# Cross attention with a ternary MLP: stages in a new order, VectorE's chains in pieces, and h transposed by DMA

## What was changed

Five things are done at once.

- The stage jobs stand in another order. `x`, `q` and the last two k jobs now come between `wo` and `xq`; `xq` moves from unit 19 to 23, so that it is twelve units behind `wo` instead of eight. `k0` moves to unit 1, `v2` to 35, `out0` to 39, `v3` to 45.
- The quantising chains of VectorE (`quantise_x`, `quantise_h`) are cut into pieces, and the pieces stand between the parts that empty `stage`.
- ScalarE's tanh stands one unit sooner in its program (behind the exponential of the unit before the gate's).
- The two transposes of h leave TensorE and `stage`: ScalarE issues a DMA transpose of each half, at units 38 and 49, each behind the completion of the one before. VectorE's copies out of PSUM fall away.
- `down` of a batch moves from unit 51 to unit 3 of the next iteration. For the last batch both transposes are issued one after the other behind the rounding of both halves.

```diff
@@ -77,13 +77,16 @@
 
 
 
-STAGE_AT = {"k0": 3, "out1": 5, "k1": 7, "o": 9, "wo": 11, "k2": 13, "k3": 15, "x": 17, "xq": 19, "gate0": 21,
-            "q": 23, "up0": 25, "v0": 27, "v1": 29, "bound": 31, "flag": 33, "out0": 35, "gate1": 37, "h0": 39,
-            "up1": 41, "v2": 43, "v3": 47, "h1": 49, "down": 51}
-MAXIMUM_AT = STAGE_AT["out0"]
+STAGE_AT = {"k0": 1, "down": 3, "out1": 5, "k1": 7, "o": 9, "wo": 11, "x": 13, "k2": 15, "q": 17, "k3": 19, "v0": 21,
+            "xq": 23, "gate0": 25, "up0": 27, "v1": 29, "bound": 31, "flag": 33, "v2": 35, "out0": 39,
+            "gate1": 41, "up1": 43, "v3": 45}
+
+TURN_AT = [38, 49]
+
+MAXIMUM_AT = STAGE_AT["v2"]
 STAGE_ORDER = sorted(STAGE_AT, key=STAGE_AT.get)
 
-MLP_ORDER = ["out1", "o", "wo", "xq", "down"]
+MLP_ORDER = ["late", "out1", "o", "wo", "xq", "down"]
 
 PREP_ORDER = ["x", "q", "bound", "flag"]
 
...
@@ -138,7 +141,7 @@
         k_first = score_banks[:len(CHUNKS)]
         v_first = [score_banks[4], score_banks[5], score_banks[0], score_banks[1]]
 
-        gate_last, up_last, hq_last = ([score_banks[2 * i + t] for t in range(TH)] for i in range(3))
+        gate_last, up_last = ([score_banks[2 * i + t] for t in range(TH)] for i in range(2))
 
 
 
...
@@ -498,16 +500,27 @@
                 act.wait_ge(gate_made, TH * f + (t + 1))
                 act.activation(gate_tanh[:, t, :], bank[:, :], ACT.Tanh, scale=gate_half[:, t:t + 1]).then_inc(tanh_ready, 1)
 
+            def turn_h(f, t):
+
+                act.wait_ge(hq_ready, TH * f + (t + 1))
+                act.wait_ge(h_turned, DMA * (TH * f + t))
+                act.dma_start_transpose(hq_t[:, t, :].rearrange("p (c q) -> p c q", q=P), h_q[:, t, :]).then_inc(h_turned, DMA)
+
             def iteration(b, par, mlp, prep):
                 for u in range(UNITS):
                     exp_unit(b, par, u)
+                    if mlp and u in TURN_AT:
+                        turn_h(b - 1, TURN_AT.index(u))
                     for t in range(TH):
-                        if mlp and u == STAGE_AT[f"gate{t}"]:
+
+                        if mlp and u == STAGE_AT[f"gate{t}"] - 1:
                             tanh_gate(b - 1, t, stage)
 
             batches(act, iteration)
             for t in range(TH):
                 tanh_gate(B - 1, t, gate_last[t])
+            for t in range(TH):
+                turn_h(B - 1, t)
 
 
         @block.tensor
...
@@ -683,17 +696,8 @@
                 bank = stage if use is not None else up_last[t]
                 pe.matmul(bank[:, :], xq_t[:, t * P:(t + 1) * P], w_tern[:, 1, :], start=True, stop=True).then_inc(up_made, 1)
 
-            def turn_hq(f, t, use):
-                pe.wait_ge(hq_ready, TH * f + (t + 1))
-                if use is not None:
-                    take_stage(use)
-                bank = stage_bf if use is not None else hq_last[t].bitcast(BF16)
-                for c in range(INNER // P):
-                    last = pe.transpose(bank[:, c * P:(c + 1) * P], h_q[:, t, c * P:(c + 1) * P], id16[:, :])
-                last.then_inc(hq_turned, 1)
-
             def make_down(f, use):
-                pe.wait_ge(hq_t_ready, TH * f + TH)
+                pe.wait_ge(h_turned, DMA * (TH * f + TH))
                 take_stage(use)
                 for t in range(TH):
                     for c in range(INNER // P):
...
@@ -727,7 +731,7 @@
                         if prep and u == STAGE_AT[f"k{i}"]:
                             make_k(n, i, stage_use(b, f"k{i}"))
                     if prep and u == MAXIMUM_AT:
-                        exact_maximum(n, 1 - par, stage_use(b, "out0"))
+                        exact_maximum(n, 1 - par, stage_use(b, "v2"))
                     for i in range(len(V_STEPS)):
                         if prep and u == STAGE_AT[f"v{i}"]:
                             make_v(n, i, stage_use(b, f"v{i}"))
...
@@ -743,6 +747,8 @@
                     if u == STAGE_AT["out0"]:
                         turn_out(b, 0, stage_use(b, "out0"))
 
+                    if b >= 2 and u == STAGE_AT["down"]:
+                        make_down(b - 2, stage_use(b, "down"))
                     if mlp and u == STAGE_AT["out1"]:
                         turn_out(f, 1, stage_use(b, "out1"))
                     if mlp and u == STAGE_AT["o"]:
...
@@ -758,11 +764,6 @@
                             make_gate(f, t, stage_use(b, f"gate{t}"))
                         if mlp and u == STAGE_AT[f"up{t}"]:
                             make_up(f, t, stage_use(b, f"up{t}"))
-                    for t in range(TH):
-                        if mlp and u == STAGE_AT[f"h{t}"]:
-                            turn_hq(f, t, stage_use(b, f"h{t}"))
-                    if mlp and u == STAGE_AT["down"]:
-                        make_down(f, stage_use(b, "down"))
                     if u % 2 == 1:
                         k = u // 2 - LAG
                         if k >= 0:
...
@@ -784,6 +785,7 @@
             pe.wait_ge(v_ready, len(V_STEPS))
 
             batches(pe, iteration)
+            make_down(B - 2, stage_use(B, "late"))
             for k in range(QUADS - LAG, QUADS):
                 values(B - 1, (B - 1) % 2, k)
             f = B - 1
...
@@ -877,11 +877,11 @@
                 dve.wait_ge(x_loaded, DMA * (n + 1))
                 moments_of(x_in, stats, moments, var_eps, var_ready)
 
-            def x_normal(n, par):
+            def x_bias(par):
+                dve.tensor_tensor(x_bo[:, par, :, :], x_in[:, :, :], bo_sb.unsqueeze(1).to_broadcast([P, TH, E]), ALU.add)
+
+            def x_normal(n):
                 dve.wait_ge(rstd_ready, n + 1)
-                if is_first(n):
-                    dve.wait_ge(consts_in, DMA)
-                dve.tensor_tensor(x_bo[:, par, :, :], x_in[:, :, :], bo_sb.unsqueeze(1).to_broadcast([P, TH, E]), ALU.add)
                 normalise(xn, x_in, moments, rstd).then_inc(xn_ready, 1)
 
             def take_x(n):
...
@@ -994,25 +994,33 @@
                 dve.reciprocal(scale[:, :], unit[:, :])
                 dve.drain()
 
-            def quantise_x(f):
-
+            def normalise_x(f):
                 dve.wait_ge(rstd2_ready, f + 1)
                 normalise(xn2, x2, moments2, rstd2)
+
+            def largest_x():
                 dve.drain()
                 dve.tensor_reduce(x_max[:, :], xn2[:, :, :], AX.X, ALU.max, apply_absolute_value=True)
+
+            def scale_x():
                 dve.drain()
                 scale_of(x_max, x_unit, x_scale)
                 dve.tensor_scalar(x_scale[:, :], x_scale[:, :], QMAX, None, ALU.mult)
                 dve.tensor_scalar(x_unit[:, :], x_unit[:, :], 1.0 / QMAX, None, ALU.mult)
-                dve.drain()
+
+            def round_x():
+                dve.drain()
+                for t in range(TH):
+                    dve.tensor_scalar(xn2[:, t, :], xn2[:, t, :], x_scale[:, t:t + 1], MAGIC, ALU.mult, ALU.add)
+                dve.drain()
+                dve.tensor_scalar(x_q[:, :, :], xn2[:, :, :], MAGIC, QMAX, ALU.subtract, ALU.min)
+                dve.drain().then_inc(xq_ready, 1)
+
+            def units_of_x():
                 dve.tensor_scalar(gate_half[:, :], x_unit[:, :], half_gate[:, 0:1], None, ALU.mult)
                 dve.tensor_scalar(up_unit[:, :], x_unit[:, :], w_mean[:, 1:2], None, ALU.mult)
-                for t in range(TH):
-                    dve.tensor_scalar(xn2[:, t, :], xn2[:, t, :], x_scale[:, t:t + 1], MAGIC, ALU.mult, ALU.add)
                 dve.drain()
                 dve.tensor_tensor(h_unit[:, :], gate_half[:, :], up_unit[:, :], ALU.mult)
-                dve.tensor_scalar(x_q[:, :, :], xn2[:, :, :], MAGIC, QMAX, ALU.subtract, ALU.min)
-                dve.drain().then_inc(xq_ready, 1)
 
             def take_xq(f):
                 dve.wait_ge(xq_turned, f + 1)
...
@@ -1034,10 +1042,13 @@
                 if bank is stage:
                     taken.then_inc(stage_free, 1)
 
-            def quantise_h(f, *halves):
+            def largest_h(*halves):
                 cols = slice(halves[0], halves[-1] + 1)
                 dve.drain()
                 dve.tensor_reduce(h_max[:, cols], hid[:, cols, :], AX.X, ALU.max, apply_absolute_value=True)
+
+            def scale_h(*halves):
+                cols = slice(halves[0], halves[-1] + 1)
                 dve.drain()
                 dve.tensor_tensor(h_max[:, cols], h_max[:, cols], h_unit[:, cols], ALU.mult)
                 dve.drain()
...
@@ -1045,19 +1056,15 @@
                 dve.scalar_tensor_tensor(out=h_scale[:, cols], in0=h_scale[:, cols], scalar=QMAX, in1=h_unit[:, cols],
                                          op0=ALU.mult, op1=ALU.mult)
                 dve.tensor_scalar(out_unit[:, cols], out_unit[:, cols], down_unit[:, 0:1], None, ALU.mult)
+
+            def round_h(*halves):
+                cols = slice(halves[0], halves[-1] + 1)
                 dve.drain()
                 for t in halves:
```

(154 more changed lines are left out.)

## What the kernel has to compute

```python
def _L0_xattn_ref(x, y, wq, bq, wk, bk, wv, bv, wo, bo):
    q = (x @ wq + bq).reshape(B, Sq, H, D).transpose(0, 2, 1, 3)
    k = (y @ wk + bk).reshape(B, -1, H, D).transpose(0, 2, 1, 3)
    v = (y @ wv + bv).reshape(B, -1, H, D).transpose(0, 2, 1, 3)
    scores = jnp.einsum('bhqd,bhkd->bhqk', q, k) / jnp.sqrt(jnp.asarray(D, x.dtype))
    attn = jax.nn.softmax(scores, axis=-1)
    out = jnp.einsum('bhqk,bhkd->bhqd', attn, v)
    return out.transpose(0, 2, 1, 3).reshape(B, Sq, E) @ wo + bo
...
def _act_quant(x):
    scale = 127.0 / jnp.clip(jnp.max(jnp.abs(x), axis=-1, keepdims=True), 1e-05)
    return jnp.clip(jnp.round(x * scale), -128.0, 127.0) / scale
...
def _bitlinear(x, w):                     # w rounded to -1, 0, 1 times its mean size
    return jnp.einsum('bsi,oi->bso', _act_quant(x), _weight_quant(w))
...
    x = x + _L0_xattn_ref(_layernorm(x, axis=-1), ctx_768, ...)
    gate = jax.nn.silu(_bitlinear(_layernorm(x), w_gate))
    up = _bitlinear(_layernorm(x), w_up)
    return x + _bitlinear(gate * up, w_down)
```

## Baseline

| | |
|---|---|
| median of 3 runs | 1040.23 us (1037.97 to 1042.26) |
| the profiled execution, its own time | 1041.66 us |
| its span in the profile | 1039.7 us |
| TensorE matmuls busy | 897.6 us, 86% |
| ScalarE busy | 814.8 us, 78% |
| VectorE busy | 526.7 us, 51% |
| GpSimd busy | 186.2 us, 18% |
| mean granted TensorE clock | 0.95 of full speed |

### One profiled run, no edit

The page is one execution under the profiler, slowest core; times in us unless marked ns, Lnnn a source line. Parts: engine busy times, 40 slices in busy tenths (PEclk is TensorE's granted clock), DMA queues, the critical chain, the costliest instruction groups (busy, mean ns, idle before and its releaser), DMA issues.

```text
span 1039.7 us, 20862 instructions
## 1 busy us (share of the span) xinstructions
PE 897.6 (86%) x7946; PEld 324.3 (31%) x7946; DVE 526.7 (51%) x1698; ACT 814.8 (78%) x884; POOL 186.2 (18%) x220
## 2 busy tenths in 40 slices
PE   5498898898989989898898889989898898989992
PEld 4133233332323323232333323333332333323221
DVE  6253555545456454555545455554645645455335
ACT  3398788787877878788887978878787887878990
POOL 0221303021030301303021030302103021130000
PEclk8599999998999999899999989999999999999995
DMA  5985644719264381744629264461825538173000
GB/s 109 170 126 103 115 74 76 107 51 132 55 102 67 75 117 46 121 71 74 105 56 127 55 110 61 95 106 50 125 63 87 82 72 122 44 117 51 7 6 6
DMA packets 83220, 86.72 MB, mean 83 GB/s; under 512 B 9267, under 2 KB 79508, under 8 KB 83092
## 3 DMA queue, kind: packets, MB, share of 16 engines
q1 hardware_dynamic: 81574, 84.73, 48.2%
q0 software_dynamic: 1536, 0.54, 0.3%
HBM read 60.04 MB, written 25.18 MB: 82 GB/s over the span
## 4 chain that ended last, share of the span: by engine, by line
PE 62%; DVE 14%; issue 10%; ACT 6%; DMA 4%; DVEq 2%; SPq 1%; POOL 0%; POOLq 0%
PE acc L632 29%; PE scores L616 15%; PE stage L529 5%; PE stage L538 5%; ACT probs L494 5%; DMA k_scratch<-k_parts 2%; DVE xn L872 2%; PE stage L645 2%; DVE gate_act L1025 2%; DVE k L813 1%; DVE x_scale L1005 1%; ACT gate_tanh L499 1%; DMA y_t<-ctx_t 1%; DVE k_parts L815 1%; DVE acc_sb L960 1%
## 5 line engine op out<-in xcount | busy, mean ns | idle before, releaser
L494 ACT ACTIVATE probs<-scores 128x1024 f32<-128x1024 f32 (+1 forms) x832 | 790.5, 1031 | 186.6 <-PE scores L616 186.4
L632 PE MATMUL acc<-probs,v_ones 128*18 128x512 f32 (+1 forms) x3328 | 451.4, 615 | 0.5
L616 PE MATMUL scores<-q_rows,k_rows 50*128 50x256 bf16 (+1 forms) x3328 | 264.9, 278 | 16.7 <-DMA q_rows<-s_scratch 13.2
L616 PEld LDWEIGHTS scores<-q_rows,k_rows 50*128 50x128 bf16 (+1 forms) x3328 | 131.3, 97 | 398.2 <-ACT probs L494 314.0
L427 POOL TENSOR_TENSOR rstd<-var_eps,minus_half 128x2 f32<-128x2 f32 x32 | 23.9, 748 | 391.5 <-DVE var_eps L868 391.5
L813 DVE TENSOR_SCALAR_CACHE_REDUCE k<-stage 128x512 f32<-128x512 f32 (+1 forms) x60 | 34.5, 576 | 110.5 <-PE stage L529 110.5
L632 PEld LDWEIGHTS acc<-probs,v_ones 128*18 128x18 f32 (+1 forms) x3328 | 56.3, 96 | 100.5 <-ACT probs L494 42.1
L437 POOL DMA_DIRECT2D s_scratch<-shift_parts x16 | 8.9, 558 | 349.0 <-DVE shift_parts L954 349.0
L857 DVE COPY v_ones<-stage 128x256 f32<-128x256 f32 (+1 forms) x120 | 39.3, 369 | 49.6 <-PE stage L538 45.9
L529 PE MATMUL stage<-y_t,kv_sb 97*128 97x512 f32 (+1 forms) x120 | 58.6, 571 | 0.9 <-DMA y_t<-ctx_t 0.9
L538 PE MATMUL stage<-kv_sb,y_t 97*128 97x128 f32 (+1 forms) x390 | 58.6, 289 | 0.0
(11 more groups left out here) (127 smaller groups left out, 650.8 us busy)
## 6 DMA issues: line engine op xcount, KB each, us to landing
k_rows<-k_scratch SPq DMA_DIRECT2D x192, 128.0 KB, 4.8
k_rows<-k_scratch SPq DMA_DIRECT2D x96, 144.2 KB, 5.7
k_scratch<-k_parts SPq DMA_DIRECT2D x32, 384.0 KB, 6.1
y_t<-ctx_t SPq DMA_DIRECT2D x15, 600.4 KB, 4.7
k_scratch<-k_parts SPq DMA_DIRECT2D x16, 432.8 KB, 6.7
q_rows<-q_scratch SPq DMA_DIRECT2D x96, 64.0 KB, 2.3
q_scratch<-q_parts SPq DMA_DIRECT2D x16, 192.0 KB, 6.9
x_in<-x SPq DMA_DIRECT2D x16, 128.0 KB, 4.6
```

The costliest lines, as they stand in the source:

```text
L494: act.activation(probs[0:n, probs_slot(par, u), :], scores[0:n, SLOTS[par][u], :], ACT.Exp, scale=SCORE_SCALE).then_inc(exped, 1)
L616: last = pe.matmul(scores[0:KEYS[t], SLOTS[par][u], a * BANK + i * SQ:a * BANK + (i + 1) * SQ], k_rows[rows, par, p, t * P:t * P + KEYS[t] ...
L632: last = pe.matmul(acc[32 * c:32 * c + VW, :], v_ones[0:n, par, t, g * STRIPS + c, :], pair, start=(t == 0), stop=(t == TILES - 1))
```

## Forecast, written ahead of the run

The prediction took TensorE's in-order queue to set the pace. About 91 us of waits, matmuls and half clock were to go and 21 us to be given back: 1040 - 91 + 21 = 970 us, range 942 to 1012.

## On the chip

The edit saved 4.4% of the run time.

The kernel after takes 992.8 us (median of 4 runs, 991.8 to 998.3) against 1039.7 us for the kernel before on the same chip. The ratio is 0.956, with a 95% interval of 0.952 to 0.960. It is 47 us faster; the forecast was 70 us.

The account below looks back on a forecast made before the run.

Parts of the forecast that it names:

- The h transposes leave TensorE, with 21.7 us of waits and 11.7 us of matmuls.: On TensorE, moving h's transposes to DMA was to remove 21.7 us of waits and 11.7 us of matmuls.
- Twelve units instead of eight, so nearly all of the 37.5 us before x_q go.: Before x_q's transposes on TensorE: twelve units from wo and a cut chain were to remove nearly all 37.5 us of waits.
- Half-clock stretches give 20 us more.: On TensorE, half-clock stretches after stops, about 3 us each in about half of 14 batches, were to give some 20 us.
- What was to be given back: Costs set against the gain: DMA waits at down, two serial transposes at the end and waits on ScalarE, 21 us.
- 14 us of waits for the DMA at `down`: At down in the next batch's unit 3, TensorE was to wait about 1 us a batch for the transposed half, 14 us.
- The end: At the kernel's end, two serial DMA transposes replacing TensorE's were to cost 4 us.
- The 3 us allowed for waits on ScalarE: As ScalarE's own idle time shrinks, waits on it were allowed 3 us.

## Looking back

### Why the direction was right and a third of the gain was missing

**The main cause of the 47 us: the gates leave the shared PSUM bank sooner.** A stage job of TensorE waits until the bank of the job before it is empty, and a gate's bank is emptied by VectorE only behind ScalarE's tanh. Before the change TensorE waited 21.7 us at the job behind gate1 and 10.1 us at the job behind gate0; after it, 10.6 us at both together. With the changed kernel's tanh put back behind the exponential of its own unit it took 1019.9 us instead of 992.8: that one line carries 27 of the 47 us in the new order, and 24.0 us of wait before `up` came back with it. It needs the rest around it. Alone in the old kernel it gave 10 us (1030.9 against 1041.1), because there VectorE worked through the whole h chain of the other half until 450.28 and took the gate at 450.40, though the tanh had ended at 449.48. Two things ended within 0.11 us of each other there before the change, tanh and chain, so moving either alone uncovers the other. The changed kernel moved both: at gate1 VectorE had stood idle for 3.22 us when it took the gate, 0.04 us after the tanh's end. Whether the pieces of the h chain or the new order freed it was not tried apart.

**"The h transposes leave TensorE, with 21.7 us of waits and 11.7 us of matmuls."** The forecast put those waits down to the quantising of h. The row said that they ended with the taking of the gate, and h was only the job that stood behind gate1. With the DMA transposes alone (and `down` moved to the next iteration for them), the old kernel took 1028.4 us: 12 us, not 33. With the changed kernel's h transposes put back on TensorE it took 1003.2 us: 37 of the 47 us are there without the DMA, and the DMA is worth the other 10.4 us. The waits did go in the kernel after, but mostly by the earlier tanh and the order, not by what the forecast named: that this term came out in size was luck.

**"Twelve units instead of eight, so nearly all of the 37.5 us before x_q go."** This is the step that failed. 26.1 us stayed, 1.83 us in nearly every batch. The distance was counted from wo, where the chain begins, and not from where its last pieces stand. The new order puts the scaling and the rounding behind the taking of the last k chunk and in front of the emptying of v0's bank, and TensorE needs both before x_q's transpose: the slack behind the last k chunk is two pairs of units, as before the change, not six. With the chain in one piece again, in front of the third k chunk, the kernel took 981.1 us and those waits were gone, at 1.3 us a batch before q and 4.7 us more before `up`. Only 3.1 us of waits were saved in all, and most of the 12 us came from the clock, which was 1.00 instead of 0.98 over 808 us. So x_q's chain, cut and placed as it was, costs 12 us against the whole chain ahead of the third k chunk; how much of that is the cutting and how much the place was not tried apart, and the place also takes the chain out of GpSimd's way.

**What made the last pieces too long is GpSimd.** Its third k split begins at the moment in which the last k chunk is copied, which is also when those pieces begin. The clip of x's largest values, two numbers on each partition, took 1.17 us beside it and the scaling of x 1.54 us, ending 0.02 and 0.28 us after GpSimd's instruction, and they took 0.17 and 0.48 us when GpSimd was made to start once x_q was ready. That one wait took the changed kernel from 992.8 to 965.4 us, and the kernel before from 1040.0 to 1007.6. The waits that went and did not come back elsewhere are some 14 us in each; the rest is clock (0.954 to 0.968 and 0.950 to 0.972 over the whole execution). In the kernel after each of the two began just behind a GpSimd subtraction, the clip 0.06 us and the scaling 0.02 us. In the kernel before, the normalising of x2 began 0.02 us behind one and took 1.53 us, against 0.60 us with GpSimd delayed. That kernel also shows an instruction that took no longer than usual: a reciprocal at 427.18 took its 0.17 us in the middle of a GpSimd subtraction (427.02 to 428.30), and only the scaling of two numbers behind it, begun at 427.42, lasted until 428.33, 0.91 us against 0.17 us with GpSimd delayed. Why the one is held up and not the other, no run shows.

**"Half-clock stretches give 20 us more."** They gave about 6. The granted clock fell to half behind stops of 2.65 us in 9 of 14 batches before, and behind stops of 1.83 us in 10 of 14 after: the eight value matmuls behind one take 1.91 us, against 1.05. A stretch at half lasted 3.4 us, three of those before 6.8 us, so that one cost at most 1.7 or 3.4 us where the forecast took 3. Over the whole executions the mean was 0.950 of full speed for 1039.7 us and 0.954 for 989.6 us, so what the clock withheld fell from about 52 to 46 us (an estimate, and an upper one, of what it gave back). The term hung on the x_q step and fell with it. With those stops gone (changed kernel, GpSimd delayed), or cut to 1.0 to 1.4 us (old kernel, GpSimd delayed), the clock was 1.00 from batch to batch.

**What was to be given back.** 14 us of waits for the DMA at `down` did not come: a transposed half lands in 2.8 us, and only the end waits. The end was right: from the end of h's rounding to `down`'s first matmul it was 1.78 us and is 5.05 us, two transposes one after the other, 3.3 us where 4 were forecast. The 3 us allowed for waits on ScalarE did not come either (1.0 us before the scores, 2.0 before the change). Not forecast at all were gains of 10.1 us before q and 8.9 us before the transposes of the attention's output (24.0 to 15.1 us, counting the 8.5 us that moved with the branch to v2), and a loss of 10.6 us before `up`. The 9.0 us more before the value matmuls are no loss: they are the gates' matmuls, which have no record in the trace after.

The sum as measured: 11.4 (x_q) + 21.7 (behind gate1) + 10.1 (q) + 8.9 (output) + about 10 (h matmuls: 30 sets of four, 0.32 us from the start of a set to the next matmul) + about 6 (clock) is 68; less 10.6 (`up`) and 3.3 (end) it is 54, against the 50.1 us between the two profiled executions whose rows these are. Some 4 us are not accounted for. That the time lies not further from the forecast is in part luck: the x_q and clock terms fell short by some 40 us, and against that stood 19 us of gains that it did not name and 17 us of waits that it allowed and that did not come.

Open is how the 20 us that remain with the tanh put back (1040 to 1020) divide between the order and the DMA; the DMA was worth 12 us alone and 10 us with the rest, so that about 10 are left for the order and the pieces if the parts simply add up, which the tanh's do not (10 us alone, 27 with the rest). Which of its moved stages brings them was not tried.

### What to carry to other kernels

Read a wait on a shared buffer by what ended it: it belongs to whoever empties the job before, not to the job that stands and waits. Where two paths end together, moving one gains little, and the change that moves both looks as if either had done it. When a chain is cut into pieces, count its slack from the last piece and from what runs on the neighbouring engines at that moment, not from its beginning; a wait that keeps a second engine off the critical pieces was worth 27 us here. Before idle time is added up, compare the matmul records with the weight loads: work without a record stands as idle time.

### What the runs showed of the hardware

- VectorE's TENSOR_SCALAR instructions from SBUF to SBUF that began 0.02 to 0.06 us behind a GpSimd subtraction ended only behind it. In the kernel after, the clip of two numbers a partition took 1.17 us beside a subtraction of 1.21 us, and two scalings of 128 x 128 took 1.54 us beside one of 1.28 us; with GpSimd's split delayed they took 0.17 and 0.48 us. In the kernel before, the two that normalise x2 took 1.53 us beside a subtraction of 1.21 us, and 0.60 us with the split delayed. A RECIPROCAL of two numbers a partition took its usual 0.17 us there, in the middle of a GpSimd subtraction of 1.28 us, and the scaling of two numbers behind it took 0.91 us, against 0.17 us with the split delayed.
- Behind stops of 2.65 us or a little more ahead of x_q's transposes the granted clock fell to 0.50 of full speed in 9 of 14 batches before the change, and behind stops of 1.83 us or a little more in 10 of 14 after it. Before the change it also fell behind two stops of 1.71 and 1.72 us ahead of h0. These stretches at half began between 0.8 us before and 1.6 us after the end of the stop and lasted 3.4 us, three of those before the change 6.8 us. In the kernel before with GpSimd's split delayed, TensorE stopped three times a batch (x_q, q, h0) for 0.99 to 1.72 us, and the granted clock was 1.00 over 808 us. So the length of the one stop does not decide it; what else does is open.
- A DMA transpose of 128 x 512 bf16 (SBUF to SBUF) landed in 2.8 us in the median of the kernel after. ScalarE went on with exponentials while one was issued there (1.21 us, from 444.65): the eight behind it took 7.66 us in a row, from 444.67. In the old kernel with the DMA transposes one landed only after 9.3 us, and `down` started 9.4 us after its issue; why is open, since the load of 600 KB issued 0.5 us behind it stood behind 12 others too.
